# Attention on one core: the scores of a group's eight tiles formed in four visits of two tiles instead of seven visits

## The edit

Three calls of `scores` move up in TensorE's order, so that the scores of tiles t-4, t-2 and t follow directly on those of t-5, t-3 and t-1. No instruction is added or taken away, and no other engine's order is touched.

```diff
                     if late:
                         scores(h, t - 5)
+                        scores(h, t - 4)
                     turn(h, h3, t - 11, 0)
-                    if late:
-                        scores(h, t - 4)
                     turn(h, h3, t - 11, 1)
...
                     if late:
                         scores(h, t - 3)
+                        scores(h, t - 2)
                     turn(h, h3, t - 10, 1)
                     turn(h, h3, t - 9, 0)
-                    if late:
-                        scores(h, t - 2)
                     turn(h, h3, t - 9, 1)
                     if late:
                         scores(h, t - 1)
+                    if late or g == 1:
+                        scores(h, t)
                     turn(h, h3, t - 8, 0)
                     turn(h, h3, t - 8, 1)
                     turn(h, h3, t - 7, 0)
-                    if late or g == 1:
-                        scores(h, t)
```

## The computation

```python
attn = jnp.einsum('bhqd,bhkd->bhqk', q, k)
attn = attn + position_bias
attn = attn / SCALE
attn = jax.nn.softmax(attn, axis=-1)
y = jnp.einsum('bhqk,bhkd->bhqd', attn, v)
```

## Where the time went without the edit

| what | value |
|---|---|
| time, median of 3 | 2009.02 us (2008.24 to 2009.05) |
| profiled execution, its own time | 2008.51 us |
| its span in the profile | 2006.5 us |
| PE (TensorE matmul) busy | 1995.6 us, 99% |
| DVE (VectorE) busy | 1567.5 us, 78% |
| ACT (ScalarE) busy | 1292.0 us, 64% |
| POOL (GpSimd) busy | 993.4 us, 50% |
| granted TensorE clock | 9 (90% or more) in all 40 slices |
| chain that ended last | PE 96% |
| `scores` (L1436), 1024 matmuls | mean 430 ns |
| transposes (L1535), 4096 | mean 274 ns |
| bias (L1083 DVE), 512 | mean 1220 ns |
| copies of halves, DVE L1145 and ACT L654, 512 each | mean 684 and 594 ns |

### One profiled run, no edit

The page is one execution under the profiler, slowest core; times in us unless marked ns, Lnnn a source line. Parts: engine busy times, 40 slices in busy tenths (PEclk is TensorE's granted clock), DMA queues, the critical chain, the costliest instruction groups (busy, mean ns, idle before and its releaser), DMA issues.

```text
span 2006.5 us, 37498 instructions
## 1 busy us (share of the span) xinstructions
PE 1995.6 (99%) x13956; PEld 1595.9 (80%) x13956; DVE 1567.5 (78%) x2524; ACT 1292.0 (64%) x2327; POOL 993.4 (50%) x995
## 2 busy tenths in 40 slices
PE   9999999999999999999999999999999999999999
PEld 8888877777777777777777777888888888888887
DVE  6454559999999999999999996677766766767773
ACT  3323259999999999999999996664434443433441
POOL 1121227777777777778777786552311312311220
PEclk9999999999999999999999999999999999999999
DMA  8666578545556656555655544883253253234223
GB/s 300 224 211 219 196 249 223 167 123 162 166 155 178 179 130 164 148 167 162 189 153 133 158 133 117 270 295 112 64 195 104 66 177 100 84 126 153 95 63 116
DMA packets 150884, 322.31 MB, mean 161 GB/s; under 512 B 15538, under 2 KB 48306, under 8 KB 149170
## 3 DMA queue, kind: packets, MB, share of 16 engines
q1 hardware_dynamic: 119378, 262.25, 44.6%
q10 hardware_dynamic: 31328, 57.68, 7.8%
HBM read 246.47 MB, written 73.40 MB: 159 GB/s over the span
## 4 chain that ended last, share of the span: by engine, by line
PE 96%; ACT 1%; DVE 1%; issue 1%; DMA 1%; SPq 0%; ACTq 0%; DVEq 0%; POOL 0%; POOLq 0%
PE bank L1535 23%; PE bank L1726 17%; PE bank L1702 14%; PE bank L1420 13%; PE bank L1436 12%; PE bank L1553 12%; PE bank L1619 3%; PE bank L1478 1%; PE bank L1638 1%; DMA y<-y_scr 1%; PE bank L1453 1%; DVE h_sum L1322 0%; PE bank L1444 0%; ACT xs L690 0%; SPq L411 0%
## 5 line engine op out<-in xcount | busy, mean ns | idle before, releaser
L1083 DVE CUSTOM_DVE_ANT_0 xs<-bank,bias_sb 128x1024 f32<-128x1024 f32 x512 | 609.6, 1220 | 30.6 <-PE bank L1436 30.2
L690 ACT ACTIVATE xs<-xs,exp_bias 128x1024 f32<-128x1024 f32 x512 | 582.3, 1143 | 11.4 <-DVE exp_bias L1083 9.1
L571 POOL TENSOR_SCALAR xs<-xs,inv_sum 128x1024 f32<-128x1024 f32 x512 | 569.7, 1127 | 25.2
L1535 PEld LDWEIGHTS bank<-ident,xs 128*128 128x128 f32 x4096 | 467.7, 140 | 101.1 <-issue 44.3
L1535 PE MATMUL bank<-ident,xs 128*128 128x128 f32 x4096 | 536.3, 274 | 3.3 <-ACT probsT L654 1.7
L1145 DVE COPY probsT<-bank 128x512 f32<-128x512 f32 x512 | 334.4, 684 | 20.4 <-PE bank L1535 20.4
L1436 PE MATMUL bank<-pack 128*128 128x512 f32 x1024 | 347.5, 430 | 0.1
L654 ACT ACTIVATE probsT<-bank 128x512 f32<-128x512 f32 x512 | 289.9, 594 | 75.2 <-PE bank L1535 66.7
L567 POOL TENSOR_TENSOR inv_sum<-row_sum,minus_one 128x2 f32<-128x2 f32 x256 | 178.9, 699 | 218.3 <-ACT xs L690 218.3
L1553 PE MATMUL bank<-probsT,v_sb 128*32 128x256 f32 x4096 | 247.3, 382 | 0.0
L605 POOL TENSOR_TENSOR w_sum<-w_raw,w_sum 128x256 f32<-128x256 f32 x32 | 38.7, 1209 | 321.6 <-DVE wb_lo L1239 320.3
(11 more groups left out here) (152 smaller groups left out, 3116.4 us busy)
## 6 DMA issues: line engine op xcount, KB each, us to landing
bias_sb<-bias SPq DMA_DIRECT2D x128, 512.0 KB, 5.7
pack<-q_scr SPq DMA_DIRECT2D x128, 256.0 KB, 5.8
pack<-k_scr SPq DMA_DIRECT2D x128, 256.0 KB, 6.4
w_raw<-W SPq DMA_DIRECT2D x128, 256.0 KB, 2.8
k_scr<-qk_out ACTq DMA_DIRECT2D x32, 512.0 KB, 3.7
q_scr<-qk_out ACTq DMA_DIRECT2D x32, 512.0 KB, 7.7
w_raw<-W1c SPq DMA_DIRECT2D x32, 512.0 KB, 3.6
xin<-x SPq DMA_DIRECT2D x8, 1024.0 KB, 7.5
```

Source lines behind the costliest of these rows:

```text
L571: pool.tensor_scalar(xs[:, k, :], xs[:, k, :], inv_sum[:, k:k + 1], 0.0, ALU.mult, ALU.add).then_inc(normalised, 1)
L690: act.activation(xs[:, i, :], xs[:, i, :], ACT.Exp, bias=exp_bias[:, i:i + 1], scale=-1.0, accum_out=row_sum[:, i:i + 1]).then_inc(exp_rea ...
L1083: dve.tensor_tensor_reduce(out=xs[:, j % NX, :], in0=scores_bank(j), in1=bias_sb[:, qt, :], scale=-INV_SCALE, scalar=3.4e38, op0=ALU.add, ...
L1535: last = pe.transpose(bank[:, pT_bank(h3, j, half), k * P:(k + 1) * P], xs[:, j % NX, kt * P:(kt + 1) * P], ident[:, :])
```

## On the chip

Slower: a run takes 4.3% more time than it did.

The kernel takes 2095.70 us (median of four, 2095.53 to 2095.91) against 2008.72 us before: a ratio of 1.0433, 95% interval 1.0421 to 1.0445, or 87.0 us more. The forecast was 2090 us, between 2065 and 2108.

What follows compares the result with a forecast made beforehand. TensorE was taken to bound the attention, with VectorE close to full. A next pair 1.1 to 1.25 us later plus 0.1 to 0.2 for ScalarE, together 1.3 us in 62 groups, gave 2009 + 81 = 2090 us, between 2065 and 2108.

Steps and rivals of the forecast that it cites:

- the early place of the scores of tile t: Third move, in TensorE's order: the only one said to cost, since t needs the bank of t-2, still in use.
- a chain on VectorE that cannot start earlier: VectorE, each group: bias of t-3 once its scores are there, a copy, bias of t-2, ending at 913.68.
- TensorE's arrival: TensorE, from t-3 to t: three tiles' scores and twelve transposes, 2.84 us, so it comes to t at 912.67.
- the release of the bank: Score bank of t-2: free for the scores of t when VectorE's bias of t-2 ends, at 913.68.
- the wait: TensorE before the scores of t: stands for about 1.0 us in each group until the bias of t-2 ends.
- The work behind it: TensorE behind the scores of t: six half tiles of transposes in a row, 2.50 to 2.65 us.
- The forecast term for ScalarE: Six half tiles outrun ScalarE, which copies four at 0.59 us each through three banks: 0.1 to 0.2 us more.
- The sum: Whole attention: 1.3 us lost in each of 62 groups, 81 us, added to 2009 us.
- The first two moves: Scores of t-4 behind t-5 and of t-2 behind t-3 in TensorE's order: said to cost nothing.
- The forecast's rival: VectorE catches up, no wait; three visits less save 9 to 19 us, about 1995 us; chance of faster 0.05.

## Looking back

### Why the prediction was right

- **What was forecast**: 2090 us (2065 to 2108), slower. Measured 2095.7 us against 2008.7 before.
- **The main cause**: the early place of the scores of tile t. They write the pair of PSUM banks that tile t-2 holds, and TensorE now reaches them before VectorE has read t-2 out, and stands for 1.2 us in each of 62 groups. Making this one move alone gave 2095.4 us, the whole loss; making the other two alone gave 2008.5 us against 2008.7, nothing.
- **Why the bank comes late** was forecast as a chain on VectorE that cannot start earlier: the scores of t-3, VectorE's bias of t-3, a copy, the bias of t-2. It was shown in four kernels that start the scores of t earlier, by one number, the time from the start of the scores of t-3 to the start of those of t: 4.00 us with the full change, 4.00 with the move alone, 4.01 with the scores of t put eight transposes later than in the change, and 3.43 when VectorE did the copy after the bias, which took 0.57 us of the copy's 0.60 out of it, and the kernel then took 2065.2 us. Before, the scores of t stood at 4.11 us, 0.1 us behind the release. Of the places between half tiles that were tried the old one was the earliest that costs nothing: one half tile earlier took 2029.7 us.
- **TensorE's arrival** was put at 2.84 us after the scores of t-3, the release of the bank at 3.85 and the wait at 1.0 us. The lost time is 1.74 us from the scores of t-1 to those of t less the 0.53 us of work, 1.2 us. Most of the difference is the hand-over from VectorE's last instruction to the matmul, 0.14 us in the chain of waits, which the sum had left out; the rest is that TensorE arrives at 2.79.
- **The work behind it**: six half tiles in a row were put at 2.50 to 2.65 us plus 0.1 to 0.2 for ScalarE's copies, 2.60 to 2.85 together; they take 2.74 us, inside the estimate. The same transposes in two runs of twelve took 1.25 and 1.23 us before, so it is 0.26 us more. The trace has 0.21 us of it where the fourth and the fifth half tile start, 0.05 and 0.14 us after ScalarE has copied out the first and the second, whose banks they need. The forecast term for ScalarE is borne out in place and size. No run changed ScalarE's copies alone; with four half tiles instead of six behind the scores the run took 1.69 us, 0.42 a half tile against 0.46.
- **The sum**: 1.3 us in each of 62 groups was forecast, 1.40 us was measured (14.86 to 16.26), and 62 times 1.40 is the 87 us. The forecast has a slip in its adding. The end of the bias, 913.68, plus 0.53 and 2.50 to 2.65 gives 916.71 to 916.86 for the next pair, 1.0 to 1.15 us late; it wrote 916.8 to 917.0 and 1.1 to 1.25. With ScalarE's 0.1 to 0.2 its terms come to 1.1 to 1.35 us, or about 2085 us at the middle. That 2090 lies as near as 6 us is in part the luck of this slip, which stood in for half of the missing 0.2 us of the wait. The term that was too small is the wait.
- **The first two moves** were said to cost nothing, and they cost nothing. The forecast's rival, a faster kernel, was built on a saving of 0.05 to 0.1 us for each visit of TensorE to the scores that falls away; it does not exist: 2.42 us for a pair of score tiles with twelve transposes behind it, 2.41 us for two single tiles with four and eight.

The wait has nearly the same length in all 62 groups (1.0 to 1.1 us in the list), and it lies on the engine that was full. The Trainium skill, "Perfetto Trace Analysis", section "Optimization Strategy", reads such gaps that repeat as a possible sign of too little SBUF or PSUM for the next tile. The trace agrees as to where the wait ends (at the release of a score bank, 64 waits, 65.0 us). But the same banks sufficed without this wait when the scores of t alone went back behind their twelve transposes (2008.5 us). More score banks were not tried, since the kernel's eight are all in use, four for scores, three for transposes and one for the output.

### What to carry to other kernels

Before an instruction is moved up on the full engine, find the engine that releases its buffer and add up the chain from what starts that chain; here it was 4.0 us from the scores of t-3. Ready work that is put behind that moment instead of before it is lost in each group: one half tile of transposes moved behind it cost 0.35 us, three cost 1.40 us. A place that looks arbitrary in a tuned order can be exactly the earliest free one, so try the moves of a regrouping one at a time. To judge such a wait, take starts of one instruction relative to another in several kernels: a distance that stays while the work between the two changes (4.00, 4.00, 4.01) points to a dependency, and taking a link out of the supposed chain tests it (3.43 without the copy).

### What the hardware showed that was not expected

- Changing between scores and transposes costs TensorE nothing that can be seen. Within a run the transposes start 0.11 us apart, and the scores behind the run start 0.03 us after its last transpose: four transposes take 0.36 us to the next scores, eight 0.80, twelve 1.23 to 1.25. So joining two runs loses 0.08 us, about what a pair of score tiles saves against two single ones, 0.07 us.
- A short wait on TensorE can leave hardly any gap. In the kernel with the scores of t eight transposes later, 0.34 us was lost in each group, 21 us in the kernel, and the wait list has none of it. A transpose is recorded for 0.27 us, so the record of eight reached 0.24 us past the start of the scores before (910.39 + 1.04 against 911.19); with the wait it ends 0.08 us ahead of them (911.54 + 1.06 against 912.68). The distance from start to start shows the whole loss.
- From the end of VectorE's bias to the start of the matmul that waits for it the chain of waits has 0.14 us, in the three groups of the changed kernel that it was read for and in one of the kernel with VectorE's copy behind the bias.
